# The first scan of a fused cross-attention, attention and mixture-of-experts layer: order of its run-up, place of its gate, and the zero fill in twelve transfers

**Profiler page.** The page is one execution under the profiler, slowest core; times in us unless marked ns, Lnnn a source line. Parts: engine busy times, 40 slices in busy tenths (PEclk is TensorE's granted clock), DMA queues, the critical chain, the costliest instruction groups (busy, mean ns, idle before and its releaser), DMA issues.

```text
span 1823.3 us, 26633 instructions
## 1 busy us (share of the span) xinstructions
PE 1495.2 (82%) x9104; PEld 1155.2 (63%) x9104; DVE 1183.9 (65%) x1731; ACT 891.7 (49%) x1974; POOL 810.3 (44%) x807
## 2 busy tenths in 40 slices
PE   5345787778967788777768998899999999999994
PEld 2134555555645565455555666678787999999973
DVE  4689768998589996699954343433323656656445
ACT  3443256775357764467733664211212666666510
POOL 0587135663266542466523212223432655555444
PEclk8555896888968899878988999989999999999997
DMA  5721000211101111011114002821210877777464
GB/s 179 269 75 35 3 23 29 61 57 36 42 18 59 53 42 42 6 35 49 52 44 182 24 25 93 329 87 69 94 63 8 321 261 239 258 255 241 159 219 161
DMA packets 94486, 195.74 MB, mean 107 GB/s; under 512 B 8769, under 2 KB 25665, under 8 KB 91025
## 3 DMA queue, kind: packets, MB, share of 16 engines
q1 hardware_dynamic: 89232, 177.26, 28.2%
q0 software_dynamic: 5120, 16.78, 2.7%
HBM read 140.40 MB, written 53.61 MB: 106 GB/s over the span
## 4 chain that ended last, share of the span: by engine, by line
PE 54%; DVE 17%; issue 17%; ACT 6%; POOL 5%; DMA 1%; DVEq 0%; SPq 0%; ACTq 0%; POOLq 0%
PE scores L596 21%; PE bank L596 14%; DVE HS L1634 6%; DVE YA L1644 5%; PE bank L662 3%; PE bank L730 3%; PE bank L780 2%; ACT bank L1185 2%; PE scores L717 2%; PE bank L745 2%; POOL yab L2309 2%; PE scores L704 1%; PE bank L1008 1%; PE bank L650 1%; POOL GB L2121 1%
## 5 line engine op out<-in xcount | busy, mean ns | idle before, releaser
L2121 POOL TENSOR_TENSOR GB<-DU,BB 128x512 f32<-128x512 f32 x256 | 327.6, 1301 | 65.5 <-DVE DL L1616 37.2
L662 PE MATMUL bank<-ident,HS 128*128 128x128 f32 x856 | 175.9, 341 | 161.2 <-DVE YA L1644 105.9
L1634 DVE TENSOR_TENSOR_SCAN HS<-bank,GB 128x512 f32<-128x512 f32 x224 | 272.1, 1215 | 37.0 <-ACT bank L1185 17.5
L662 PEld LDWEIGHTS bank<-ident,HS 128*128 128x128 f32 x856 | 120.4, 172 | 202.9 <-DVE YA L1644 132.9
L1185 ACT ACTIVATE bank<-DL,aneg 128x512 f32<-128x512 f32 x224 | 154.8, 691 | 154.4 <-DVE HS L1634 153.6
L1644 DVE SCALAR_TENSOR_TENSOR YA<-bank,Ct,YA 128x512 f32<-128x512 f32 x214 | 157.5, 736 | 10.6 <-PE bank L662 9.0
L596 PE MATMUL scores<-xth,wgh 128*128 128x256 f32 x552 | 158.2, 287 | 2.2 <-DVE fa L2003 1.3
L730 PE MATMUL bank<-ident,EX 128*128 128x128 f32 x640 | 130.8, 305 | 34.0 <-ACT PT L1230 21.0
L596 PE MATMUL scores<-xth,wgl 128*128 128x256 f32 x552 | 156.3, 283 | 0.0
L596 PE MATMUL scores<-xtl,wgh 128*128 128x256 f32 x552 | 156.2, 283 | 0.0
L1222 ACT ACTIVATE EX<-scores,nm 128x128 f32<-128x128 f32 (+3 forms) x256 | 132.1, 520 | 22.9 <-DVE nm L1686 21.9
(11 more groups left out here) (276 smaller groups left out, 3749.7 us busy)
## 6 DMA issues: line engine op xcount, KB each, us to landing
wgr<-wffn_in SPq DMA_DIRECT2D x108, 384.0 KB, 6.4
wdr<-wffn_in SPq DMA_DIRECT2D x81, 256.0 KB, 3.4
BB<-b_scratch SPq DMA_DIRECT2D x64, 256.0 KB, 3.2
xg<-V SPq DMA_DIRECT2D x1, 11776.0 KB, 39.2
xr<-xg SPq DMA_DIRECT2D x23, 512.0 KB, 5.6
yg<-ysb SPq DMA_DIRECT2D x23, 512.0 KB, 6.3
hah<-hhd SPq DMA_DIRECT2D x5, 1024.0 KB, 5.4
hal<-hhd SPq DMA_DIRECT2D x5, 1024.0 KB, 8.3
```

What stands on the lines that cost most here:

```text
L662: mm = nc.tensor.transpose(state_bank(s, q)[:, et * P:(et + 1) * P], HS[:, n % 2, et, tt * P:(tt + 1) * P], ident[:])
L1634: nc.vector.tensor_tensor_scan(HS[:, n % 2, et, :], decay_bank(s, k), GB[:, k % 4, :], 0.0, ALU.mult, ALU.add).then_inc(scan_done, 1)
L2121: nc.gpsimd.tensor_tensor(GB[:, k % 4, :], DU[:, et, :], BB[:, n % 2, :], ALU.mult).then_inc(gb_ready, 1)
```

**Starting point.**

- median of three runs: 1825.88 us (1823.09 to 1829.24)
- the profiled execution: 1825.08 us, span 1823.3 us
- PE / PEld busy: 1495.2 us (82%) / 1155.2 us (63%)
- DVE busy: 1183.9 us (65%)
- ACT busy: 891.7 us (49%)
- POOL busy: 810.3 us (44%)
- granted TensorE clock, the span in 40 slices: tenths of full speed: 8 in the first, 5 in the next three
- the gate's products on DVE (L1605), first scan: 4, together 2.6 us
- transfers to landing: zero fill 11,776 KB in 39.2 us; a row of B 256 KB, median 3.2 us
- chain that ended last: PE 54%, DVE 17%, issue 17%, ACT 6%, POOL 5%, DMA 1%

**Task.**

```python
# B, L, H = 4, 512, 512; channels DI = 512, context width 256, states NS = 16, DR = 16
def ssm(ctx, z, ...):                      # z = layernorm(x)
    x = einsum('ed,bld->bel', in_proj_w, ctx)
    u = silu(depthwise_conv(x, conv_w) + conv_b)      # 4 taps
    x_dbl = einsum('ke,bel->bkl', x_proj_w, u)
    dt_lo, Bm, Cm = x_dbl[:, :DR], x_dbl[:, DR:DR + NS], x_dbl[:, DR + NS:]
    delta = softplus(einsum('er,brl->bel', dt_proj_w, dt_lo) + dt_proj_b)
    # for every state n: h = exp(delta * A_n) * h + delta * u * B_n;  y += h * C_n
    y = scan(...) + D * u
    return swapaxes(y * silu(z), 1, 2)

x = x + tanh(g_xattn) * ssm(ctx_1024, layernorm(x), ...)
x = x + tanh(g_ffn) * ffn(layernorm(x), ...)   # causal attention with rope, router,
                                               # 8 experts (top 2) and a shared one
```

**Modification.** Round -1 becomes a function of its own, first_scan, on four engines. On TensorE the step sizes' product follows the narrow product xd at once, into four banks, with half of the D term ahead of xd and half behind the step sizes; the D term is made a channel group at a time over four banks. On ScalarE and VectorE the gate's tanh and product come after the first states of the scan, one row group per state, with the tanh in another buffer (PT), so that the step sizes no longer wait for the gate's reads. The sums into YA follow the scan by four blocks, as before. The weights' rounding on ScalarE goes from behind block 8 to after state 2 in program order, with its remainder on GpSimd at blocks 16, 24, 32 and 40. The zero fill is issued in twelve transfers, one behind each row load from the fifth row on, in place of one transfer.

```diff
@@ -391,6 +396,16 @@
         def turned_bank(b, v):
 
             return PB
+
+        def delta_bank(s, et):
+            return HT[et % 2] if s else (A[0], A[1], HT1, HT0)[et]
+
+        def du_bank(s, tt):
+            return HT[(tt + 1) % 2] if s else (CX, PB, A[2], A[3])[tt]
+
+        def gate_place(s, rt):
+
+            return TS[:, 2 + rt % 2, :] if s else PT[:, 2 + rt % 2, :]
 
         def quad(q):
 
...
@@ -444,8 +459,11 @@
                 for i in range(T4):
                     load_x(1, i)
                 sp.wait_ge(rows_made, 9)
-                sp.dma_start(xg.rearrange("(n p) h -> p n h", p=P),
-                             V[:, 0:1, :].broadcast_to([P, 2 * NT, H])).then_inc(zfill, 16)
+
+            def zero_slots(j):
+
+                slots = xg.rearrange("(n p) h -> p n h", p=P)[:, 4 * j:min(4 * j + 4, 2 * NT), :]
+                sp.dma_start(slots, V[:, 0:1, :].broadcast_to([P, min(4, 2 * NT - 4 * j), H])).then_inc(zfill, 16)
 
             def rows_out(b, i, step):
                 t = T4 * b + i
...
@@ -497,6 +515,8 @@
                 for q in range(NQ):
                     if s < B and q + 2 < NS:
                         load_b_row(s, q + 2)
+                    if s == 0 and 2 <= q < 14:
+                        zero_slots(q - 2)
                     if s == 0 and q in (4, 6):
                         load_weights(q // 2)
                     i, m = quad(q)
...
@@ -629,7 +649,7 @@
                 if tt > 1:
                     pe.wait_ge(yi_done, T4 * s + tt - 1)
                 for et in range(T4):
-                    mm = nc.tensor.matmul(HT[(tt + 1) % 2][:, et * P:(et + 1) * P],
+                    mm = nc.tensor.matmul(du_bank(s, tt)[:, et * P:(et + 1) * P],
                                           DU[:, et, tt * P:(tt + 1) * P], ddiag[:, et, :], start=True, stop=True)
                 mm.then_inc(yi_mm, 1)
 
...
@@ -641,13 +661,15 @@
                 mm.then_inc(ct_mm, 1)
 
             def delta(s, et):
-                if et == 0:
+                if s == 0:
+                    pe.wait_ge(xd_ready, 1)
+                elif et == 0:
                     pe.wait_ge(yi_done, T4 * s + 4)
-                if et == 1:
+                elif et == 1:
                     pe.wait_ge(ct_ready, s + 1)
-                if et > 1:
+                else:
                     pe.wait_ge(dt_rel, T4 * s + et - 1)
-                nc.tensor.matmul(HT[et % 2][:], dtproj[:, et * P:(et + 1) * P], xd[0:DR, :],
+                nc.tensor.matmul(delta_bank(s, et), dtproj[:, et * P:(et + 1) * P], xd[0:DR, :],
                                  start=True, stop=True).then_inc(dt_mm, 1)
 
             def turn_states(s, q):
...
@@ -883,6 +905,38 @@
                         turn(b, HG * (q + 1))
                     if q >= 0:
                         weigh(b, q)
+
+            def du_part(et):
+
+                if et == 0:
+                    pe.wait_ge(ddiag_s, T4)
+                pe.wait_ge(u_done, et + 1)
+                for tt in range(T4):
+                    mm = nc.tensor.matmul(du_bank(0, tt)[:, et * P:(et + 1) * P], DU[:, et, tt * P:(tt + 1) * P],
+                                          ddiag[:, et, :], start=True, stop=True)
+                    if et == T4 - 1:
+                        mm.then_inc(yi_mm, 1)
+
+            def first_scan():
+                for et in range(T4):
+                    inproj(0, et)
+                du_part(0)
+                du_part(1)
+                xdbl(0)
+                for et in range(T4):
+                    delta(0, et)
+                du_part(2)
+                du_part(3)
+                pe.wait_ge(yi_done, 1)
+                for tt in range(T4):
+                    mm = nc.tensor.transpose(CX[:, tt * N3:(tt + 1) * N3], xd[:, tt * P:(tt + 1) * P],
+                                             ident[0:N3, 0:N3])
+                mm.then_inc(ct_mm, 1)
+                for n in range(NS):
+                    for tt in range(T4):
+                        turn_states(0, T4 * n + tt)
+                for tt in range(T4):
+                    turn_z(0, tt)
 
             def round_(b, s):
                 att, scn = b >= 0, s < B
...
@@ -940,11 +991,11 @@
             pe.wait_ge(const_in, 96)
             pe.wait_ge(consts, 7)
             shared = shared_pieces()
-            for r in range(-1, B):
-                if r == 0:
-                    pe.wait_ge(attc_in, 80)
-                    pe.wait_ge(rt_split, 2)
-                    pe.wait_ge(wal_done, KC)
+            first_scan()
+            pe.wait_ge(attc_in, 80)
+            pe.wait_ge(rt_split, 2)
+            pe.wait_ge(wal_done, KC)
+            for r in range(B):
                 round_(r, r + 1)
             for step in range(3):
                 finish(B - 1, T4 - 1, step)
...
@@ -1364,6 +1415,37 @@
                 context(b, NQ - 1)
                 early_round(SE - 1)
 
+            def first_scan():
+                conv_start(0, 0)
+                conv_start(0, 1)
+                conv_tanh(0, 0)
+                conv_tanh(0, 1)
+                conv_start(0, 2)
+                conv_start(0, 3)
+                conv_tanh(0, 2)
+                conv_tanh(0, 3)
+                xdbl(0)
+                for et in range(T4):
+                    delta_abs(0, et)
+                    if 0 < et < 3:
+                        z_rows(0, et - 1)
+                delta_exp(0)
+                for et in range(T4):
+                    delta_log(0, et)
+                decay(0, 0)
+                decay(0, 1)
+                for tt in range(VT):
+                    y_start(0, tt)
+                keep_c(0)
+                z_rows(0, 2)
+                z_rows(0, 3)
+                for n in range(NS):
+                    if n < T4:
+                        z_tanh(0, n)
+                    for k in range(T4 * n + 2, min(T4 * n + 6, NB)):
+                        decay(0, k)
+                    if n % 2 == 0 and 0 < n <= 2 * KC:
+                        round_weights(n // 2 - 1)
             def round_(b, s):
                 att, scn = b >= 0, s < B
                 if b > 0:
...
@@ -1602,12 +1679,12 @@
 
             def z_gate(s, rt):
                 dve.wait_ge(z_t, T4 * s + rt + 1)
-                nc.vector.scalar_tensor_tensor(ZS[:, rt, :], TS[:, 2 + rt % 2, :], 1.0, ZS[:, rt, :],
+                nc.vector.scalar_tensor_tensor(ZS[:, rt, :], gate_place(s, rt), 1.0, ZS[:, rt, :],
                                                ALU.add, ALU.mult).then_inc(z_done, 1)
 
             def delta_relu(s, et):
                 dve.wait_ge(dt_abs, T4 * s + et + 1)
-                nc.vector.tensor_scalar(DL[:, et, :], HT[et % 2][:], chan[:, et, TAPS + 1:TAPS + 2], 0.0,
+                nc.vector.tensor_scalar(DL[:, et, :], delta_bank(s, et), chan[:, et, TAPS + 1:TAPS + 2], 0.0,
                                         ALU.add, ALU.max).then_inc(dt_rel, 1)
 
             def delta_sum(s, et):
...
@@ -1637,18 +1714,22 @@
             def add_state(s, q):
                 n, tt = divmod(q, T4)
                 if q < T4:
-                    dve.wait_ge(yi_done, T4 * s + T4)
+                    dve.wait_ge(yi_done, T4 * s + T4 if s else VT)
+                    dve.wait_ge(ct_ready, s + 1)
                 else:
-                    dve.wait_ge(y_acc, NB * s + q - T4 + 1)
+                    dve.wait_ge(y_acc, adds(s, q - T4) + 1)
                 dve.wait_ge(hT_ready, NB * s + q + 1)
                 nc.vector.scalar_tensor_tensor(YA[:, tt, :], state_bank(s, q), Ct[:, tt, n:n + 1], YA[:, tt, :],
                                                ALU.mult, ALU.add).then_inc(y_acc, 1)
 
             def scan_out(s):
                 for tt in range(T4):
-                    dve.wait_ge(y_acc, NB * s + NB - T4 + tt + 1)
+                    if s or tt < VT:
+                        dve.wait_ge(y_acc, adds(s, NB - T4 + tt) + 1)
+                    else:
+                        dve.wait_ge(yi_done, tt + 1)
                     dve.wait_ge(zT_ready, T4 * s + tt + 1)
-                    nc.vector.tensor_tensor(YA[:, tt, :], z_bank(tt), YA[:, tt, :], ALU.mult).then_inc(y_z, 1)
+                    nc.vector.tensor_tensor(YA[:, tt, :], z_bank(s, tt), YA[:, tt, :], ALU.mult).then_inc(y_z, 1)
                 for tt in range(T4):
                     dve.wait_ge(y_z, T4 * s + tt + 1)
                     row = xa[:, s % 2, tt, :]
...
@@ -1805,6 +1886,32 @@
                         finish(b, i - 1, m)
                     early_ends(q, True)
                 context(b, NQ - 1)
+
+            def first_scan():
+                conv(0, 0)
+                conv(0, 1)
+                silu_u(0, 0)
+                silu_u(0, 1)
+                conv(0, 2)
+                conv(0, 3)
+                silu_u(0, 2)
+                silu_u(0, 3)
+                z_stats(0)
+                for et in range(T4):
+                    delta_relu(0, et)
+                for et in range(T4):
```

(78 more changed lines are left out.)

**Forecast.** The first scan runs alone, with DVE the limit there; 14.5 + 6.3 + 7 - 3 = 25 us come off its end, and the TensorE chain behind keeps the shift. Predicted 1801 us, range 1793 to 1811.

**Effect.** Change in run time: -1.6%.

The changed kernel took 1797.42 us (median; 1795.86 to 1800.83) against 1825.7 us for the kernel before beside it: ratio 0.984, 95% interval 0.9823 to 0.9857, so 28 us (1.6%) faster. Its profiled execution took 1800.83 us, span 1799.0 us.

The account below looks back on a forecast made before the run.

Parts of the forecast that it names:

- The run-up: Serial work before POOL's first input product at 57.31 us: step sizes' product starts about 13.5 us earlier; 14.5 us gained.
- The late row: In the first scan, POOL's 8.59 us wait for a row behind the zero fill and DVE's 6.3 us stall should go.
- The weights: In the first scan, DVE waits 11.7 us for POOL, mostly at the 4.5 us remainders; about 7 us go.
- The gate: Four gate products (2.6 us) and a little queueing move into the scan on DVE, the limit there: plus 3 us.
- The other side: Each 1 MB zero part takes about 3.3 us and delays the row behind it: twelve stalls, 40 us, 1841 us; slower 0.03.

**Why the prediction was right.**

**The main cause.** The scan of the first batch, which has the chip to itself, ends 26.8 us earlier (187.37 to 160.61 us). Three pieces make it. The zero fill no longer stands ahead of the row of B (the B values of one state, 256 KB, broadcast) that the scan needs next. The remainder of the attention's weights on GpSimd no longer waits, between two products of the scan, for its rounding on ScalarE. And the run-up, the serial work ahead of the scan, is 15.5 us shorter, of which 10.1 us are left at the scan's end, as the gate's products, moved into the scan, cost VectorE 5.2 us there. What a piece is worth depends on which others are there:

| kernel | last scan block ends | median |
|---|---|---|
| before | 187.37 us | 1825.7 to 1826.3 us |
| only the fill in twelve parts | 183.06 us | 1822.09 us |
| fill in parts, weights later, old run-up | 170.70 us | 1810.0 us |
| the whole change | 160.61 us | 1797.42 us |
| the whole change, but one fill | 180.23 us | 1818.5 us |
| the whole change, but weights in their old place | 168.63 us | 1807.06 us |
| the whole change, but the gate ahead of the step sizes | 158.99 us | 1797.97 us |

All that follows keeps the shift: in all seven kernels the median less the end of the last scan block is 1636.8 to 1639.3 us.

Read down the first four rows, the pieces are worth 4.3, 12.4 and 10.1 us at the end of the scan. Read from the whole change backwards, the split fill is worth 19.6 us and the weights' place 8.0 us. The split fill is what lets the other pieces through: with one fill of 11.8 MB, asked for at about 36 us, the third row of B came at 76.3 to 76.5 us whether the scan asked for it at 62.8 or at 46.8 us, and DVE stood 21.4 us in place of 6.3. In the changed kernel it is asked for at 47.4 us and the first part of the fill at 57.5 us. Whether one fill that began later would do as well was not tried.

The Trainium skill ("DMA: Bandwidth & Descriptors", Queues, rings and completion order) says that descriptors of one issuing queue are consumed in ring order on each DMA engine. The traces agree: a row asked for 16 us earlier behind the same fill came at the same time. With the fill in parts of 1 MB, each behind a row, the rows landed in 3.4 us (median; 3.2 before) and the latest in 5.1 us (13.5 before).

**The run-up.** Forecast: the step sizes' product on TensorE starts 13.5 us earlier, its passes gain 1 to 3 us from the clock, the 8.7 us between the last absolute value on ScalarE and the first product of the scan stay, 14.5 us in all. Measured: it starts 13.0 us earlier (40.51 to 27.53), its eight passes take 3.7 us for 7.41 because they now lie ahead of the fall of the clock (granted clock 1.00 there, 0.50 before), and from the last absolute value's end to the first product it is 8.67 us (8.66 before). Of the 3.7 us that the passes gained 2.5 came through, as the last absolute value now starts 1.25 us behind the last pass (0.04 us before); ScalarE norms two row groups between the absolute values. The start of the scan came 15.5 us earlier. The step was right, for the reason given, and 1 us too small.

**The late row.** Forecast: DVE's stall of 6.3 us behind the late row goes. It went, but the step was incomplete. The term was the stall of the old timing, taken as if it stood beside the run-up's gain. It doesn't: with one fill put back the scan began 16.0 us earlier than before (41.30 for 57.31 us), and the stall grew from 6.3 to 21.4 us, which eats 15.1 us of it. The sum came out because all pieces were there.

**The weights.** Forecast: of 11.7 us of DVE's waits for POOL about 7 go. All went but the 1.2 us at the first product, so 10.5 us: this term was mis-sized by 3.5 us. Before, a remainder of 4.5 us on POOL also waited for its rounding on ScalarE, together 6.7 us. With the rounding ahead, eight products and a remainder take POOL 14.5 us (9.95 and 4.54), eight scans and adds take DVE 14.2 us, and no wait of DVE for POOL is left inside the scan: the four buffers cover the rest. With rounding and remainder put back in their old place alone, DVE waited 11.8 us for POOL again and the scan ended 8.0 us later; that is less than the 10.6 us of waits that came back, because the gate's products then took 2.7 us in place of 5.9.

**The gate.** Forecast: the gate's four products, 2.6 us, and a little queueing add 3 us on DVE. It was 5.2 us (5.9 us by their own records, less overlap with their neighbours). The price was taken from the 0.69 us that each takes beside an idle POOL; beside POOL's products they took 1.35 to 1.81 us. With the gate ahead of the step sizes again, the scan began 4.35 us later and took 6.0 us less, and the kernel took 1797.97 us for 1797.42: of the change, this piece brought nothing.

**The sum.** 14.5 + 6.3 + 7 - 3 = 24.8 us was forecast, called 25; 15.5 + 6.3 + 10.5 - 5.2 = 27.1 us by the measured terms, less 0.3 us of small waits, is the 26.8 us of the trace. The gains were put 1.0 us (run-up) and 3.5 us (weights) too low and the gate's cost 2.2 us too low, so that the errors in part cancelled; that the sum lies so close is in that part luck. The medians differ by 28.3 us; the 1.5 us above the trace's figure are within the spread of single executions.

**The other side.** The forecast named as the strongest way to a slower kernel that each part of the fill takes 3.3 us and holds up the row behind it, up to 1841 us. A part took longer than that, 5.7 us (median) from its request to its landing, but the next row was asked for 4.5 us or more behind it, and no row was late in the changed kernel: DVE waited for nothing inside the scan beyond 0.53 us.

**What to carry to other kernels.**

A small transfer that the critical path needs should not be asked for behind a large one on the same queue that nobody needs soon. Here its landing was then fixed by the large one, and of 16.0 us gained ahead of it 15.1 us vanished in the wait. Before adding up the gains of several pieces, ask for each wait whether it ends at an absolute time (a queue drains) or at a time relative to the work (an engine finishes); only the second kind moves along. Moving work "beside" a saturated engine is no gain by itself: here DVE was busy for 99.5% of the scan, so each gate product there was paid in full, and beside POOL's products at two to almost three times its price (1.35 to 1.81 us for 0.69).

**What the runs showed of the hardware.**

A VectorE product with both inputs in SBUF did not run to its end beside a GpSimd product. Timeline of the kernel after, two of the gate's four products:

```profile
64.21 1.30 POOL L2222 TENSOR_TENSOR GB<-DU,BB 128x512 f32<-128x512 f32 x1 [0.51 <-DVE HS L1711]
64.69 1.36 DVE L1682 SCALAR_TENSOR_TENSOR ZS<-PT,ZS 128x512 f32<-128x512 f32 x1
...
81.41 1.29 POOL L2222 TENSOR_TENSOR GB<-DU,BB 128x512 f32<-128x512 f32 x1 [0.46 <-DVE HS L1711]
...
81.90 1.35 DVE L1682 SCALAR_TENSOR_TENSOR ZS<-PT,ZS 128x512 f32<-128x512 f32 x1
```

POOL's products end at 65.51 and 82.70 us, the gate's at 66.05 and 83.25: 0.54 and 0.55 us behind. The other two fit this: one ended at 57.67 us behind a POOL product's end at 57.13, and one of 1.81 us, begun 0.03 us behind a POOL product, ended 0.55 us behind it. The scans and adds, which take one input from PSUM, kept their 1.21 and 0.72 us beside the same POOL products. With the weights put back in their old place POOL was waiting when the gate came, and DVE won instead:

```profile
56.01 0.68 DVE L1682 SCALAR_TENSOR_TENSOR ZS<-PT,ZS 128x512 f32<-128x512 f32 x1
56.31 4.76 POOL L2227 TENSOR_TENSOR wal<-wraw,wah 128x2048 fp32r<-128x2048 f32 x1 [1.88 <-ACT wah L1242]
```

The gate took 0.68 us, and the remainder that began 0.3 us later took 4.76 us in place of 4.53. All four gate products of that kernel took 0.68 us; another of them began at 65.88 us, 0.04 us ahead of a POOL product, and that product took 1.78 us in place of 1.28. The first product of the scan pays the same way in the kernel before and in the changed one, 1.77 us for 1.28, beside DVE's last step-size product, which began 0.04 to 0.05 us ahead of it (the line is of the changed kernel):

```profile
41.77 0.69 DVE L1699 SCALAR_TENSOR_TENSOR DU<-DU,DL 128x512 f32<-128x512 f32 x1
```

In both orders the second instruction ended some 0.15 us sooner than if all of its own time had come behind the first one's end. The Trainium skill ("SBUF — State Buffer", SBUF: two separate sides) says that VectorE and GpSimd share one pair of ports, which a VectorE instruction with two SBUF inputs and a GpSimd instruction that reads SBUF take exclusively, and that the one that comes second is blocked until the first is done. These rows agree with it both ways round.
